# The order of two products in the down stage of a recurrent and gated layer

### What is the reference?

```python
xn = _layernorm(x)
s = W_out( scan(lam * h + gamma * (W_in xn + b_in)) ) + b_out + xn   # over stretches of 2048 tokens
h = silu(xn @ wg.T) * (xn @ wu.T)          # wg, wu: 3072 x 1024, / 127
g = silu(h @ wd.T)                         # wd: 1024 x 3072, / 127
x = x + s * g
```

### What does the change do?

`Q2` is issued before `Q6` on TensorE. On VectorE the residual sum of the next block and the subtraction that makes the last operand `s4` (which must wait for `Q2`) now stand ahead of the eviction of `Q6`. The semaphore targets are renumbered to match.

```diff
-Q4, Q1, Q6, Q2, Q7, Q5, Q3 = range(7)
+Q4, Q1, Q2, Q6, Q7, Q5, Q3 = range(7)
...
-E_U2, E_S4, E_U3A, E_C21A, E_U3B, E_C21B, E_C22A, E_C22B, E_C12A, E_C12B = 1, 3, 4, 5, 6, 7, 8, 9, 10, 11
+E_S4, E_U2, E_U3A, E_C21A, E_U3B, E_C21B, E_C22A, E_C22B, E_C12A, E_C12B = 1, 2, 4, 5, 6, 7, 8, 9, 10, 11
...
             for m in range(2):
                 product(m, 4, a11, stream(0), True)
-            eng.wait_ge(s_hs, n_hs(k, 2))
-            for m in range(2):
-                product(m, 6, s2, stay(T2), True)
             eng.wait_ge(s_b[1], 16 * (k - 1))
             for m in range(2):
                 eng.wait_ge(s_cp, n_cp(k, m))
                 product(m, 4, a12, stream(1), False)
+            eng.wait_ge(s_hs, n_hs(k, 2))
+            for m in range(2):
+                product(m, 6, s2, stay(T2), True)
             eng.wait_ge(s_hs, n_hs(k, 3))
...
             if k == KW - 1:
                 out_weights()
+            if k < NT:
+                residual(k + 1)
+            eng.wait_ge(s_down, n_q(k, Q2, 1))
+            eng.drain()
+            eng.tensor_sub(h4[:, 1, 0], h4[:, 1, 0], hs2).then_inc(s_e, 1)
             for m in range(2):
                 eng.wait_ge(s_cp, n_cp(k, m))
                 eng.wait_ge(s_down, n_q(k, Q6, m))
                 add(pu[m], 6 + m, pu[m])
-            if k < NT:
-                residual(k + 1)
-            eng.wait_ge(s_down, n_q(k, Q2, 1))
-            eng.drain()
-            eng.tensor_sub(h4[:, 1, 0], h4[:, 1, 0], hs2).then_inc(s_e, 1)
             eng.drain()
```

More of the change, by code:

```diff
@@ L920, in down @@
                 out_weights()
[L921 to L924, removed]
             if k < NT:
@@ L929, in down @@
             eng.tensor_sub(h4[:, 1, 0], h4[:, 1, 0], hs2).then_inc(s_e, 1)
+            for m in range(2):
+                eng.wait_ge(s_cp, n_cp(k, m))
+                eng.wait_ge(s_down, n_q(k, Q6, m))
+                add(pu[m], 6 + m, pu[m])
             eng.drain()
```

### What did one profiled run look like?

The page is one execution under the profiler, slowest core; times in us unless marked ns, Lnnn a source line. Parts: engine busy times, 40 slices in busy tenths (PEclk is TensorE's granted clock), DMA queues, the critical chain, the costliest instruction groups (busy, mean ns, idle before and its releaser), DMA issues.

```text
span 1163.6 us, 23086 instructions; the slowest of 8 cores (1155.6 to 1163.6 us)
## 1 busy us (share of the span) xinstructions
PE 1122.7 (96%) x7544; PEld 734.1 (63%) x7544; DVE 788.3 (68%) x1042; ACT 365.3 (31%) x687; POOL 664.4 (57%) x576
## 2 busy tenths in 40 slices
PE   3999999889999999999999999999999999999997
PEld 2454445776448864588546884488744886468843
DVE  4474857788776667766767667766677667776663
ACT  3153033222333323333223333333233331433311
POOL 3261168565076853587464862758535885458736
PEclk9999999999999999999999999999999999999999
DMA  8999960978567886588567785768855786758723
GB/s 246 262 285 251 312 174 11 261 242 264 134 231 219 255 252 200 193 249 254 195 197 235 258 281 145 248 217 256 281 156 198 246 250 220 217 208 256 234 83 127
DMA packets 86933, 256.09 MB, mean 220 GB/s; under 512 B 36384, under 2 KB 36384, under 8 KB 81568
## 3 DMA queue, kind: packets, MB, share of 16 engines
q1 hardware_dynamic: 82128, 231.24, 63.5%
q0 software_dynamic: 2096, 13.89, 5.4%
q10 hardware_dynamic: 2592, 9.48, 2.0%
HBM read 223.39 MB, written 28.31 MB: 216 GB/s over the span
## 4 chain that ended last, share of the span: by engine, by line
PE 85%; DMA 5%; DVE 4%; DVEq 2%; issue 2%; POOLq 1%; ACT 1%; SPq 1%; ACTq 0%
PE pb L385 38%; PE pb L496 18%; PE pb L338 9%; PE pb L365 7%; PE pb L440 6%; PE pb L476 4%; DMA wbuf<-wd_t 3%; PE pb L430 2%; DVE guT L781 1%; DMA xbuf<-xe 1%; DVE u L976 1%; DVEq L854 1%; DMA wbuf<-sums 1%; DVEq L984 1%; POOLq L1293 0%
## 5 line engine op out<-in xcount | busy, mean ns | idle before, releaser
L385 PE MATMUL pb<-tsum,wbuf 128*128 128x256 f16 x2688 | 320.8, 273 | 1.5 <-DMA wbuf<-sums 1.3
L385 PEld LDWEIGHTS pb<-tsum,wbuf 128*128 128x128 f16 x2688 | 261.4, 98 | 34.6 <-issue 2.0
L385 PE MATMUL pb<-xnbT,wbuf 128*128 128x256 f16 x2016 | 250.4, 272 | 10.2 <-DVE u L976 8.2
L385 PEld LDWEIGHTS pb<-xnbT,wbuf 128*128 128x128 f16 x2016 | 195.9, 98 | 39.0 <-issue 15.0
L1292 POOL TENSOR_TENSOR c<-c,s_sb 128x512 bf16<-128x512 bf16 x64 | 95.1, 1486 | 165.5 <-ACT c L690 156.5
L1241 POOL TENSOR_TENSOR wbuf<-wbuf 128x1024 f16<-128x1024 f16 x77 | 163.7, 2126 | 8.4 <-DMA wbuf<-wgb_t 7.0
L1249 POOL TENSOR_TENSOR hbT<-c,silu 128x256 f16<-128x256 f32 x84 | 56.4, 671 | 175.8 <-ACT silu L624 175.8
L624 ACT ACTIVATE silu<-c 128x256 bf16<-128x256 f32 x252 | 104.5, 415 | 138.1 <-DVE c L976 135.0
L976 DVE SCALAR_TENSOR_TENSOR c<-pb,pu 128x512 f32<-128x512 f32 x168 | 116.1, 691 | 19.5 <-PE pb L385 16.6
L781 DVE TENSOR_TENSOR_SCAN guT<-lam_sb,carry,guT 128x512 bf16<-128x512 f32 x64 | 100.2, 1601 | 25.4 <-ACT guT L599 24.9
L496 PE MATMUL pb<-wbuf,hbT 128*128 128x512 f16 x504 | 112.2, 379 | 4.3 <-DMA wbuf<-wd_t 3.5
(11 more groups left out here) (118 smaller groups left out, 1332.0 us busy)
## 6 DMA issues: line engine op xcount, KB each, us to landing
wbuf<-sums SPq DMA_DIRECT2D x84, 768.0 KB, 5.8
wbuf<-wgb_t SPq DMA_DIRECT2D x84, 512.0 KB, 5.6
wbuf<-wd_t SPq DMA_DIRECT2D x21, 1536.0 KB, 10.0
wbuf<-wga_t SPq DMA_DIRECT2D x84, 256.0 KB, 5.2
out<-xbuf SPq DMA_DIRECT2D x31, 512.0 KB, 7.9
wdfull<-wgu_t SPq DMA_DIRECT2D x12, 1024.0 KB, 18.0
xbuf<-xe SPq DMA_DIRECT2D x6, 2048.0 KB, 13.0
sums<-wbuf ACTq DMA_DIRECT2D x12, 768.0 KB, 15.9
```

Source lines behind the costliest of these rows:

```text
L385: ins = eng.matmul(bank[:, half * 256:half * 256 + 256], w[:, half * 512 + kc * 128:half * 512 + kc * 128 + 128], rhs(kc), start=(first an ...
```

### What were the times without the change?

| what | value |
|---|---|
| median of 3 runs | 1165.48 us (1162.33 to 1167.23) |
| the profiled execution's own time | 1165.33 us |
| its span (slowest core) | 1163.6 us |
| TensorE matmuls | busy 1122.7 us, 96% |
| VectorE | busy 788.3 us, 68% |
| ScalarE | busy 365.3 us, 31% |
| GpSimd | busy 664.4 us, 57% |
| chain of waits, down stage matmuls (L496) | 18% |
| chain of waits, streamed down weights | 3% |

### What happened to the run time?

Change in run time: +2.4%.

The changed kernel takes 1194.1 us, against 1166.36 us of the kernel before in the same series: a ratio of 1.0242, with a 95% interval of 1.0225 to 1.0259. It is 27.7 us slower. Both times are medians of six runs; in one of the six before and in two of the six after, the cores of one die ran at a lower clock, and over the others, which alone give the ratio, the medians are 1165.48 and 1193.6 us, 28.1 us apart. The profiled execution took 1193.37 us. Its spans are 1183.8 to 1191.6 us, and the mean granted clock of the cores (the share of its full clock that TensorE was given) is 0.987 to 0.991 where it was 0.998 or 0.999.

A forecast was written before the change was run, and what follows sets the result against it. The prediction took TensorE to bound the down stage, the new order exposing waits: 17 us of copy stalls plus 2 us of eviction waits less 3.5 us gained made 15.5 us, so 1181 us, 8 in 10 between 1174 and 1187 us.

The forecast's parts named there:

- TensorE sets the pace, 5.18 us a pair: Down stage: TensorE runs seven pairs of products without a gap, 24 matmuls in 5.18 us; everything else hides behind them.
- The moved product must wait for the copy: Blocks 3 to 7: TensorE stalls about 3.4 us each for ScalarE's bank copy behind the next block's normalisation, 17 us in all.
- A stall costs its own length: Blocks 3 to 7, unsaid: each stall was priced at 3.4 us alone, with nothing added for the matmuls behind it.
- The eviction of banks 6 and 7, behind the residual sum and the subtraction, adds 2 us: VectorE frees bank 6 slightly late for TensorE: 0.2 to 0.4 us a block, more where transposes land late, 2 us in all.
- The waits on the third streamed block vanish, 3.5 us: Down stage: third streamed block requested about 1.6 us sooner and used 3.4 us later, removing its waits, 3.5 us in all.
- Later gaps might absorb the stall: Strongest way to no slowdown: later gaps absorb the copy stall, ending at about 1164 us; given little chance.

### Why was the prediction wrong?

The direction was right and the cause of the stall too; the size was not: 1181 us was forecast, with 1187 us as the upper bound, and 1194.1 us was measured. The main cause of the measured outcome is one wait in five blocks and what follows from it: TensorE waits 18.9 us in sum for ScalarE's copy of the bank that the moved product adds to, and with the idle time its clock falls to half, which costs another 11.3 us in the matmuls behind. The forecast sum was 15.5 us: 17 us of stalls, 2 us of later waits, less a gain of 3.5 us.

- **TensorE sets the pace, 5.18 us a pair.** Right. All differences of the down stages add up to 27.8 us, and the medians differ by 27.7 us.
- **The moved product must wait for the copy, which stands behind the next block's normalisation on ScalarE: 5 x 3.4 = 17 us.** Right in its mechanism and 1.9 us too small: it measured 18.9 us (3.70 to 4.04 us a block). The forecast's own times, a pair wanted at 719.02 and a copy done near 722.6 us, are 3.6 us apart, not 3.4 us. With the old order of products and only this wait added in five blocks the kernel took 1190.0 us against 1164.7 us. With the copies moved ahead of the normalisation, and VectorE's eviction ahead of the residual sum, the new order took 1168.3 us.
- **A stall costs its own length.** This was the step that failed, though it was not said: the sum priced the matmuls behind the stall at their full pace, and so put at nothing a term of 11.3 us. It is nearly all of the 12.3 us by which the sum fell short. In block 5 the granted clock fell to 0.50 in the idle stretch, and in the five blocks the next pair took 6.7 to 8.0 us instead of 5.18 us. With 16 matmuls put into the stall the pair started as late but ran in 5.18 us at a clock of 1.00, which shows that the idle time is what does it. (That kernel took 1197.4 us all the same; the next point says why.) Nothing in the profile before had such a stall in mid-kernel: its longest waits in the down stage were 1.5 us, and its cores' mean clock was 0.998 or 0.999. It did hold one sign, at its start: behind the first 21.7 us, in which TensorE was mostly idle, only 5 or 6 of the 512-column matmuls ran in each 2 us, and from 27.7 us on 11 did. The column of the granted clock reads 1.00 there all the same. The Trainium skill, "TensorE: Matmul & The Clock Gate", section "HAM oscillation — how this bites in real kernels", tells of a kernel whose work restarts cold after each wait for a transfer; the traces here agree, with a wait for ScalarE in the transfer's place.
- **The eviction of banks 6 and 7, behind the residual sum and the subtraction, adds 2 us, spread over the blocks.** The sum was near (2.6 us), but by luck, for the place was wrong. In blocks 3 to 7 there was no such wait, for the stall and the slow matmuls gave VectorE the time. It came in block 2, which had been looked at for the copies alone: there the residual sum could start only when the transposes had landed, at 314.78 us, and took 5.12 us. That this cost was small was owed to the larger one. With the stall filled, so that TensorE came back at full pace, the wait was 1.9 to 3.0 us a block in blocks 3 to 7 where 0.2 to 0.4 us had been estimated, 11.5 us in all. With the copies moved ahead of the normalisation and VectorE's order kept, it grew to 24.5 us of waits with block 2, and 12.2 us of slow matmuls, and the kernel took 1196.8 us.
- **The waits on the third streamed block vanish, 3.5 us, since it is requested sooner and used later.** They did vanish, 5.1 us by start distances with a VectorE wait of the same place. But only "used later" bore: in block 5 the request came 22.1 us into the stage where it had come 21.0 us into it. With the copies moved ahead and the eviction ahead of the residual sum, so that nothing stalled, the same order of products had gaps of 7.8 us there: in block 5 SyncE, which issues in order, was still busy with transposes and loads, and the transfer then took 12.9 us instead of 10.5 us. With the old order and the added wait they went as well. So the gain came from TensorE being late. Whether the order alone would bring one is open, as the copies moved ahead also made the transposes about 1 us later. An estimate from these rows: free of the loads 18.2 us into the stage, as in the kernel before, SyncE would have the block landed at 31.1 us even with a transfer of 12.9 us, which is when TensorE wants it.
- **Later gaps might absorb the stall**, the way to no slowdown that was given little. They did not, apart from those 5.1 us.

### What carries over to other kernels?

Before a product is moved up to an accumulator that another engine must copy first, look at what stands ahead of that copy in the other engine's program: here a 4.6 us normalisation, and its place, not the copy's 0.6 us, set the price. A stall of 3.5 us on a TensorE that otherwise never rests is to be priced with the slow matmuls behind it, here 1.5 to 2.9 us more each time. And when an early wait hides a later one, taking away the first alone can leave the time about where it was: both had to go, 1196.8 us without the first, 1168.3 us without either, and 1194.1 us with both.

### What did the runs show of the hardware?

The cost behind a wait varied although the wait did not: waits of 3.54 us each were followed in the changed kernel by 1.5 to 2.6 us of extra time, on one core and from block to block. Waits of 1.7 to 1.8 us, and one of 2.4 us in block 2, were followed by pairs of 5.18 us, and waits of 2.56 and 2.85 us, in the kernel with 16 matmuls in the stall, by pairs of 6.87 us. The fall need not show in the wait itself: at the wait of 2.85 us the granted clock was 1.00 to its end, 0.70 over the next 1.77 us, in which TensorE worked again, and 0.50 over the 2.00 us behind them.

VectorE's residual sum (four additions of 128x1024) took between 2.49 and 5.38 us for the same work. Over its stretch GpSimd (last busy column before the clock) was idle in the changed kernel's block 5, and busy 4.75 us in the kernel with 16 matmuls in the stall:

```profile
738.55:741.05 2.50, 2.50 (x9) 0.91 (x8) 2.50 (x4) 0.58 (x1) 0.00 (x0) 0.63 0.91 177
```

```profile
737.21:742.59 5.38, 5.38 (x27) 2.43 (x26) 5.38 (x4) 0.60 (x1) 4.75 (x4) 1.00 0.92 247
```

In the kernel before it was 3.46 us in block 5 with GpSimd busy for 1.73 us, and 2.49 us in block 2 with GpSimd idle and TensorE at a clock of 1.00. That the two engines hinder each other fits these four; no run isolated it. It matters here because the earlier bank results, in the kernel with 16 matmuls in the stall, let GpSimd's part begin during the residual sum, and in block 5 the eviction behind it began 25.5 us into the stage instead of 24.7 us.
